# The factor F of the inverse iteration reads the square from its SBUF copy instead of the PSUM bank

### Which function is being tuned?

```python
def _iterative_inv(mat, n_iter=6):
    I = jnp.eye(mat.shape[-1], dtype=mat.dtype)
    K = mat
    scale = 1.0 / jnp.max(jnp.sum(K, axis=-2), axis=-1)[..., None, None]
    V = scale * jnp.swapaxes(K, -1, -2)
    for _ in range(n_iter):
        KV = K @ V
        V = 0.25 * V @ (13.0 * I - KV @ (15.0 * I - KV @ (7.0 * I - KV)))
    return V

kernel_2 = softmax(einsum('bhnd,bhmd->bhnm', Q_l, K_l))
X = kernel_1 @ _iterative_inv(kernel_2) @ (kernel_3 @ v)
x = x + X @ Wo + bo            # then expert FFN, masked attention, expert FFN
```

### What was edited?

The second tensor operand of the operation that forms F is the SBUF tile `EE`, where it was the PSUM bank. Waits, signals and everything else stay.

```diff
@@ -843,7 +843,7 @@
                 if step == 0:
                     dve.wait_ge(E_first_ready, GROUPS * c + g + 1)
                 dve.wait_ge(square_copied, n)
-                v.scalar_tensor_tensor(out=group(F, g), in0=group(src, g), scalar=3.0, in1=by(core_bank[g][:, :], P),
+                v.scalar_tensor_tensor(out=group(F, g), in0=group(src, g), scalar=3.0, in1=group(EE, g),
                                        op0=ALU.mult, op1=ALU.add).then_inc(F_ready, 1)
```

### What did one profiled run look like?

The page is one execution under the profiler, slowest core; times in us unless marked ns, Lnnn a source line. Parts: engine busy times, 40 slices in busy tenths (PEclk is TensorE's granted clock), DMA queues, the critical chain, the costliest instruction groups (busy, mean ns, idle before and its releaser), DMA issues.

```text
span 1227.3 us, 30674 instructions
## 1 busy us (share of the span) xinstructions
PE 1173.5 (96%) x11200; PEld 1028.9 (84%) x11200; DVE 838.6 (68%) x2368; ACT 732.2 (60%) x2193; POOL 386.0 (31%) x490
## 2 busy tenths in 40 slices
PE   4999999999999999999999999999999999999865
PEld 2998989889898888989888898988889898898654
DVE  2456667676776867777677777767677677767665
ACT  3466576574757647485674747567484755747423
POOL 3112251432425243241523324152231514322332
PEclk9899999999999999999999999999999999999987
DMA  3000000000000000000000000000000000000000
GB/s 141 8 1 11 2 10 2 12 3 9 2 2 9 0 11 1 4 7 0 11 0 11 1 4 7 0 11 0 11 1 2 9 0 6 1 8 2 5 4 3
DMA packets 14155, 10.16 MB, mean 8 GB/s; under 512 B 3616, under 2 KB 13856, under 8 KB 13984
## 3 DMA queue, kind: packets, MB, share of 16 engines
q1 hardware_dynamic: 14112, 9.58, 2.5%
HBM read 8.52 MB, written 1.05 MB: 8 GB/s over the span
## 4 chain that ended last, share of the span: by engine, by line
PE 91%; DVE 5%; ACT 1%; issue 1%; POOL 1%; DMA 0%; POOLq 0%; SPq 0%; DVEq 0%; ACTq 0%
PE core_bank L416 24%; PE core_bank L414 23%; PE layer_bank L426 5%; PE pre_bank L485 4%; PE pre_bank L449 4%; PE layer_bank L625 4%; PE layer_bank L653 2%; PE layer_bank L557 2%; PE layer_bank L664 2%; PE layer_bank L569 2%; PE pre_bank L454 2%; PE layer_bank L575 2%; PE layer_bank L636 2%; PE pre_bank L426 1%; DVE X0T L1022 1%; PE layer_bank L550 1%
## 5 line engine op out<-in xcount | busy, mean ns | idle before, releaser
L416 PEld LDWEIGHTS core_bank<-F,EE 128*128 128x128 f32 x2560 | 320.3, 192 | 56.1 <-issue 52.1
L416 PE MATMUL core_bank<-F,EE 128*128 128x128 f32 x2560 | 343.2, 277 | 0.0
L414 PE MATMUL core_bank<-E_work 128*128 128x128 f32 x2048 | 281.0, 277 | 0.0
L414 PEld LDWEIGHTS core_bank<-E_work 128*128 128x128 f32 x2048 | 254.9, 192 | 20.1 <-issue 20.1
L714 ACT ACTIVATE EE<-core_bank 128x512 f32<-128x512 f32 x320 | 188.6, 597 | 52.4 <-PE core_bank L414 51.8
L846 DVE SCALAR_TENSOR_TENSOR F<-E_work,core_bank 128x512 f32<-128x512 f32 x256 | 173.0, 678 | 19.0 <-ACT EE L714 19.0
L718 ACT ACTIVATE E_work<-core_bank 128x512 f32<-128x512 f32 x256 | 148.0, 603 | 14.9 <-PE core_bank L416 14.9
L718 ACT ACTIVATE E_last<-core_bank 128x512 f32<-128x512 f32 x64 | 38.4, 602 | 116.2 <-PE core_bank L416 116.2
L1182 POOL TENSOR_TENSOR P<-P,rinv 128x512 f32<-128x512 f32 x64 | 66.6, 1041 | 127.2 <-DVE rinv L1074 127.2
L1128 POOL TENSOR_TENSOR rstd_q<-mv_q,const_eps 128x1 f32<-128x1 f32 x16 | 3.1, 192 | 325.2 <-DVE mv_q L854 325.2
L724 ACT ACTIVATE P<-S,negmax 128x128 f32<-128x128 f32 x256 | 99.4, 396 | 9.1 <-DVE negmax L1070 8.1
(11 more groups left out here) (197 smaller groups left out, 2219.5 us busy)
## 6 DMA issues: line engine op xcount, KB each, us to landing
packed<-weights_dram SPq DMA_DIRECT2D x1, 3577.0 KB, 12.7
x_pre<-x_dram SPq DMA_DIRECT2D x16, 64.0 KB, 1.8
ctx_pre<-ctx_dram SPq DMA_DIRECT2D x16, 64.0 KB, 1.8
x_post<-x_dram SPq DMA_DIRECT2D x16, 64.0 KB, 2.0
ctx_post<-ctx_dram SPq DMA_DIRECT2D x16, 64.0 KB, 1.9
out_dram<-x SPq DMA_DIRECT2D x16, 64.0 KB, 1.6
packed<-weights_dram SPq DMA_DIRECT2D x1, 393.0 KB, 3.3
mask_post<-mask_dram SPq DMA_DIRECT2D x16, 16.0 KB, 1.7
```

The lines of the kernel that those rows point to most:

```text
L414: last = mm(out, src[:, hd, :], src[:, hd, :], start=True, stop=True)
L416: last = mm(out, EE[:, hd, :], F[:, hd, :], start=True, stop=True)
```

### What were the times without the change?

| | before |
|---|---|
| time, median of 3 runs | 1228.24 us |
| span of the profiled execution | 1227.3 us |
| PE busy | 1173.5 us (96%) |
| DVE busy | 838.6 us (68%) |
| ACT busy | 732.2 us (60%) |
| POOL busy | 386.0 us (31%) |
| mean granted TensorE clock | 0.983 |
| forming F, line 846, 320 times | 215.0 us |

### What happened to the run time?

New time over old: 1.0055, so slower.

| | before | after |
|---|---|---|
| time, median | 1228.24 us | 1235.28 us |
| ratio, 95% interval | | 1.0055 [1.0042, 1.0067] |
| span of the profiled execution | 1227.3 us | 1232.0 us |
| one steady pass of the pipeline (start of a TensorE instruction to the start of the same one a pass later, mean of 13 passes) | 72.43 us | 72.85 us |
| forming F, sum of the 320 durations | 224.0 us | 248.2 us |

The kernel is slower by 7.0 us in the median. Thirteen passes are 0.42 us longer, which makes 5.5 us; the two passes before them take the same time in both traces (47.2 and 59.8 us), and so do the last 139 us (139.18 and 139.19 us). The other 1.5 us is not located. It is within the scatter of whole times: 25 launches of the kernel before took 1227.22 to 1229.90 us, and the profiled execution after was the fastest of its four, 1233.84 us.

What follows compares the result with a forecast made beforehand. The prediction took TensorE, busy 96% of the span, to bound the kernel. Of some 40 us of VectorE stalls most would be swallowed, leaving 1.5 to 2 us in all, hence 1230 us, range 1227.5 to 1237.

Steps and rivals of the forecast that it cites:

- TensorE bounds the kernel: Whole kernel: TensorE is busy 96% of the span, and the chain that ended last is 91% PE, 5% DVE.
- F is beside the chain: Product's weight loads: all their waits for F come to 3.6 us, so F lies beside the chain that ended last.
- The operation itself hardly changes: VectorE's F operation: 678 ns with PSUM operand against 691 ns with two SBUF inputs; 4 us more over 320 operations.
- F stalls behind GpSimd: VectorE: about 5 of 20 F begin within GpSimd operations, 0.5 us stall each, 2.5 us a pass, 40 us over 16.
- Most of that is swallowed: Between F's end and its product: gaps of 0.9 to 3 us in that pass should absorb most of F's stalls.
- 0 to 0.3 us a pass reach TensorE: TensorE: 0 to 0.3 us a pass arrives, as much again in first and last passes; 1.5 to 2 us in all.
- The strongest way to the other side: Stalled F holds VectorE's queue, then GpSimd's normalisations; 0.5 us reaches TensorE in 16 passes, about 1237 us; slower by over 0.2%: 0.38.
- 1230 us, range to 1237 us: Whole kernel's time: 1230 us, range 1227.5 to 1237, no measurable change; chance of within 0.2% 0.58.

### Why was the prediction right about the bound and the stalls, and wrong about what reaches TensorE?

The time rose from 1228.24 to 1235.28 us, ratio 1.0055 [1.0042, 1.0067]. The main cause is a single one of the 20 operations that form F in each pass. A pass has five steps with four groups of heads each. With both inputs in SBUF, the F of step 0, group 1, holds a one-column addition of GpSimd (`rstd_pre`, from the statistics of a coming sequence) for 0.41 us (0.19 to 0.60 us). GpSimd's fill of the tile S with a constant, 1.81 us long, and VectorE's normalisation `xn_pre`, which lasts until that fill ends, come that much later. With them comes the F of group 2, on which TensorE had almost no slack: a pass takes 72.85 us where it took 72.43, in 13 passes, 5.5 us. With only this F changed the kernel took 1234.60 us; with all the others changed and this one not, 1229.14 us.

- **TensorE bounds the kernel.** It does: it is 96% busy before and after, and stalls of VectorE that delayed none of its instructions cost nothing.
- **F is beside the chain, as waits for it come to only 3.6 us.** The number was right and the conclusion from it failed. A wait near zero says that the operand came in time, not by how much. The F of step 0, group 2, ended at 517.33 us and TensorE used it from 517.48 us; when it came 0.42 us later, TensorE was 0.37 us late, so the slack was 0.05 us. The prediction gave the time from F to its product as 0.9 to 3 us in that pass. In the trace it is 0.15 to 7.6 us, and the 0.15 us is this F, whose row was plain to see: two F taking 1.27 us behind an `xn_pre` of 1.94 us.
- **The operation itself hardly changes, 678 against 691 ns, 4 us in all.** The median went from 679 to 685 ns in four of the five steps, about 2 us over 320 operations. With all F but one changed, the time did not move by more than its scatter.
- **F stalls behind GpSimd: 5 of 20 by 0.5 us, 2.5 us a pass, 40 us in all.** The mechanism is real, the size was too large. An F of step 1 that took 0.68 us inside a GpSimd operation of 1.09 us took 1.53 us there after the change. In the pass looked at, four F grew by 0.24, 0.85, 0.31 and 0.09 us; the 20 together took 15.67 us where they took 14.10, and all 320 grew by 24.2 us. The Trainium skill, page "SBUF — State Buffer", section "SBUF: two separate sides", states that a VectorE operation with two SBUF inputs and a GpSimd operation that reads SBUF exclude each other, and that whichever starts first keeps the shared ports for the whole instruction. The traces agree: the F of 1.53 us starts 0.12 us into the GpSimd operation and ends 0.55 us after it.
- **Most of that is swallowed.** Right: with all F but one changed, every one of these stalls was there, up to 1.53 us long, and the time was 1229.14 us, ratio 1.0004 [0.9995, 1.0014].
- **0 to 0.3 us a pass reach TensorE, and as much again at both ends, 1.5 to 2 us in all.** This is the step that failed. The prediction followed the contention in one direction, GpSimd holding F. The other direction costs the time: F holding GpSimd. By the same rule of the Trainium skill the one that starts first wins, and here F starts 0.13 us before the addition; the trace agrees with 0.60 us for an addition that takes 0.19 us alone. The term is 0.42 us a pass, 5.5 us over 13 passes. Both ends gave nothing: the two passes before those 13 and the last 139 us take the same time in both traces, and in the first 39 us the clock differs, so nothing can be read there. The sum did not follow from its own bounds either: 0.3 us in each of 16 passes would be 4.8 us, and 1.5 to 2 us stands for some 0.1 us a pass.
- **The strongest way to the other side: 0.5 us a pass through VectorE's queue and GpSimd, 1237 us.** Close in size (0.42 us a pass), and it named the two engines that carry the delay. But it began with a stalled F; the F that does the harm takes 0.69 us, unstalled, and the GpSimd operation it hits is no normalisation of 1.04 us but an addition of one column. The sum is slightly off too: 0.5 us in 16 passes gives 1236.2 us, not 1237.
- **1230 us, range to 1237 us.** The forecast was no change that can be measured, and it was 5.3 us low. That the measured time still lies inside the range is luck: the range reached that far for the stalled F, and with those stalls alone the kernel took 1229.14 us.

That the fill is a needed link is shown too. With GpSimd's fill of S moved ahead of the addition, the changed kernel took 1229.17 us and the kernel before 1229.33 us: `xn_pre` takes 0.35 us, the F of group 2 is early, and the same delay of the addition is absorbed.

### What carries over to other kernels?

When an operand of a VectorE operation moves from PSUM to SBUF, look for every GpSimd operation that reads SBUF and starts while it runs, the tiny ones first: here a VectorE operation of 0.69 us multiplied the time of a one-column addition by three, and such additions stand in chains that others wait for (statistics, root, normalise). Then ask of each operation in VectorE's queue when its user takes it, not how long the user waited: zero wait can be a slack of 2 us or of 0.05 us. A move that costs nothing in 19 places of 20 can still lose in the one. Where an engine issues the same instructions in the same order in both kernels, the two traces show that place: it is the instruction where the distance between them grows.

### What did the runs show of the hardware that was not expected?

- The contention depends on what each side does with SBUF. GpSimd's fill of S, which only writes, and an F with two SBUF inputs did not slow each other. In the changed kernel with the fill moved, two F meet a fill:

```profile
1090.80 0.69 DVE L846 SCALAR_TENSOR_TENSOR F<-E_first,EE 128x512 f32<-128x512 f32 x1
1090.88 1.81 POOL L1175 MEMSET S<- 128x2048 f32 x1
1092.37 0.68 DVE L846 SCALAR_TENSOR_TENSOR F<-E_first,EE 128x512 f32<-128x512 f32 x1
1092.64 0.67 POOL L1154 TENSOR_TENSOR x_bo<-x_post,packed 128x128 f32<-128x128 f32 x1
```

The first F starts 0.08 us before the fill, and the fill takes its usual 1.81 us; the second starts inside the fill and takes its usual 0.68 us. The addition `x_bo`, which reads SBUF and starts inside the second F, takes 0.67 us where it takes 0.41 us elsewhere. The same kind of fill holds `xn_pre`, a tensor_scalar from SBUF to SBUF, from 0.35 to 1.94 us. The Trainium skill, page "SBUF — State Buffer", section "SBUF: two separate sides", says that two SBUF inputs contend only with a GpSimd operation that reads SBUF. The rows of the two F agree, with 1.81 and 0.68 us.

- A recorded start is not the start of the work. `xn_pre`, `v`, `q1T` and F start within 0.75 us of each other by their rows and all end within 0.1 us after the fill, in the changed kernel at 519.02 to 519.03 us where the fill ends at 518.95; the durations of 1.94, 1.68, 1.48 and 1.23 us are one wait told four times.
- The same delay has a price only where it lands. The addition for `rstd` elsewhere in the pass was also held, up to 0.64 us in place of 0.19, in the kernel with all F but one changed, and that kernel took 1229.14 us, the same as before within its interval.
